# adaLN block, one core: output, projection and m by token, m through memory, gains folded into Wo

**Trace summary.** The page is one execution under the profiler, slowest core; times in us unless marked ns, Lnnn a source line. Parts: engine busy times, 40 slices in busy tenths (PEclk is TensorE's granted clock), DMA queues, the critical chain, the costliest instruction groups (busy, mean ns, idle before and its releaser), DMA issues.

```text
span 606.6 us, 7345 instructions
## 1 busy us (share of the span) xinstructions
PE 583.7 (96%) x2585; PEld 466.9 (77%) x2585; DVE 493.7 (81%) x843; ACT 397.9 (66%) x563; POOL 337.5 (56%) x260
## 2 busy tenths in 40 slices
PE   7979899999999999999999999999999999998995
PEld 6856787877778888788888887788888888887873
DVE  5698679989597988979798996979799798857266
ACT  4444868667566885766677685677768577567470
POOL 2672755837567473757558474755846474444350
PEclk9999999999999999999999999999999999999998
DMA  8412334354443435464354535334444543020000
GB/s 342 173 76 105 104 88 160 102 174 105 120 159 106 173 77 202 105 161 123 105 181 99 168 105 163 121 115 172 114 153 105 173 106 104 2 70 0 36 35 35
DMA packets 58420, 73.00 MB, mean 120 GB/s; under 512 B 40464, under 2 KB 40464, under 8 KB 58128
## 3 DMA queue, kind: packets, MB, share of 16 engines
q1 hardware_dynamic: 58096, 71.75, 38.9%
q10 hardware_dynamic: 288, 0.79, 0.4%
HBM read 50.34 MB, written 15.37 MB: 108 GB/s over the span
## 4 chain that ended last, share of the span: by engine, by line
PE 75%; DVE 15%; DMA 3%; POOL 3%; issue 2%; ACT 1%; SPq 0%; DVEq 0%; ACTq 0%
PE drive L1063 24%; PE fc_ps L1021 24%; PE pair L1021 22%; PE pair L1028 3%; DVE spikes L786 1%; POOL var_eps_y L410 1%; DVE stats_m L729 1%; DMA hidden_f<-w_mod 1%; DVE z_lo L839 1%; DVE state L794 1%; DVE stats_y L729 1%; DVE stats_x L729 1%; DVE by_token L775 1%; POOL sq_lo L419 1%; DVE x L803 1%
## 5 line engine op out<-in xcount | busy, mean ns | idle before, releaser
L419 POOL TENSOR_TENSOR sq_lo<-hidden_f,sq_hi 128x512 fp32r<-128x512 f32 x126 | 206.0, 1645 | 153.5 <-ACT sq_hi L542 153.5
L532 ACT ACTIVATE hidden_f<-fc_ps 128x512 f32<-128x512 f32 x128 | 75.2, 588 | 49.6 <-PE fc_ps L1021 49.1
L1063 PE MATMUL drive<-sq_hi,proj_hi 128*128 128x512 f32 x256 | 102.4, 400 | 4.7 <-DVE x L803 2.6
L1021 PE MATMUL fc_ps<-m_hi,fc_hi 128*128 128x512 f32 x256 | 101.7, 397 | 0.2 <-ACT m_hi L577 0.2
L1063 PE MATMUL drive<-sq_lo,proj_hi 128*128 128x512 f32 x256 | 101.5, 397 | 0.0
L1021 PE MATMUL fc_ps<-m_hi,fc_lo 128*128 128x512 f32 x256 | 101.5, 397 | 0.0
L1063 PE MATMUL drive<-sq_hi,proj_lo 128*128 128x512 f32 x256 | 101.5, 396 | 0.0
L542 ACT ACTIVATE sq_hi<-hidden_f 128x512 fp32r<-128x512 f32 x128 | 80.6, 630 | 3.7 <-DVE hidden_f L853 0.2
L1021 PE MATMUL fc_ps<-m_lo,fc_hi 128*128 128x512 f32 x256 | 81.0, 397 | 0.1
L538 ACT ACTIVATE hidden_f<-hidden_f 128x512 f32<-128x512 f32 x124 | 78.3, 633 | 3.9
L1021 PE MATMUL pair<-h_hi,qvg_hi 128*128 128x512 f32 x176 | 71.5, 406 | 0.8 <-DVE state L794 0.4
(11 more groups left out here) (126 smaller groups left out, 1046.7 us busy)
## 6 DMA issues: line engine op xcount, KB each, us to landing
xt<-x_tok SPq DMA_DIRECT2D x16, 512.0 KB, 5.4
xc<-x_ch SPq DMA_DIRECT2D x16, 512.0 KB, 6.9
out_ch<-x SPq DMA_DIRECT2D x15, 512.0 KB, 5.4
h<-x_ch SPq DMA_DIRECT2D x14, 512.0 KB, 6.2
rows_x<-stat_rows_x SPq DMA_DIRECT2D x14, 512.0 KB, 4.5
rows_m<-stat_rows_m SPq DMA_DIRECT2D x14, 512.0 KB, 3.9
y_planes<-by_token SPq DMA_DIRECT2D x13, 512.0 KB, 2.8
rows_y<-stat_rows_y SPq DMA_DIRECT2D x13, 512.0 KB, 4.5
```

The source lines that it names most:

```text
L419: nc.gpsimd.tensor_tensor(sq_lo[:, k, :], sq[:, k % SQ, :], sq_hi[:, k, :].bitcast(F32), ALU.subtract).then_inc(sq_lo_ready, 1)
L532: nc.scalar.activation(relu[:, k % RELU, :], half(fc_ps, k % 2), ACT.Relu).then_inc(relu_ready, 1)
L1021: last = nc.tensor.matmul(out, w[:, columns:columns + P], x, start=i == 0, stop=i == n - 1)
L1063: last = nc.tensor.matmul(half(drive, j), w[:, k, j * P:(j + 1) * P], x[:, k, :], start=k == 0 and i == 0, stop=k == F - 1 and i == 2)
```

**Timings so far.**

- time, median of 3 (lowest to highest): 609.12 us (604.92 to 610.16)
- profiled execution: its time, its span: 608.45 us, 606.6 us
- mean granted clock of TensorE: 0.996
- PE busy: 583.7 us, 96%, 2585 matmuls
- PE weight loads busy: 466.9 us, 77%
- DVE busy: 493.7 us, 81%
- ACT busy: 397.9 us, 66%
- POOL busy: 337.5 us, 56%
- chain that ended last: PE 75%, DVE 15%, DMA 3%, POOL 3%, issue 2%
- projection and hidden matmuls of 128x512: 256 of each of three passes, 397 ns each as recorded
- y as 16-bit planes to memory, back transposed: 2.8 us and 4.4 us from issue to landing

**Computes.**

```python
ga = (2 * (ga >= 0) - 1) * jnp.maximum(jnp.abs(ga), 0.25)    # [batch, channel], gb likewise
h = _layernorm(x) * (1 + ca) + sa
q, v = h @ Wq.T, h @ Wv.T
y = _layernorm(q * decay_scan(v)) * ln_gamma + ln_beta
x = x + ga * ((y * silu(h @ Wg.T)) @ Wo.T)
h = _layernorm(x) * (1 + cb) + sb                            # "m" in the kernel
drive = jnp.square(relu(h @ W_fc.T)) @ W_proj.T              # 1024 hidden units
# five steps of mem = 0.9 * mem + drive - reset; the share of steps that spike
x = x + gb * (spike count / 5)
```

**Modification.** The output product and the projection swap their operands: 128 tokens of z or of the squared hidden values become the stationary weights, and the 256 output channels of Wo or Wproj move, so that sums stand by token. x1, the residual x and the result are held and stored by token. The gain ga, which now lies along the free axis, is multiplied into Wo (on GpSimd, once for each batch, from a reloaded Wo); gb is a broadcast row, multiplied to the spike count. m is normalised by token, split in two 16-bit halves, written to memory, and read back transposed. The projection of a slot stands at its end, blocks 0 and 2 (one in each bank of `drive`) and then blocks 1 and 3; the last tile's goes block by block. GpSimd adds the scaled count to x1. `last_blocks`, `project_last`, `last_spikes`, the modulation sums and the initial loads are changed to match.

```diff
+            def m_to_memory(t):
+
+                n = t - FIRST["m"]
+                sp.wait_ge(m_halves_ready, 2 * n + 2)
+                wait(sp, m_in, 16 * n)
+                sp.dma_start(m_planes.rearrange("(c p j) d -> p c (j d)", p=P, j=2),
+                             m_halves.rearrange("p c j d -> p c (j d)")).then_inc(m_halves_out, 16)
+
+            def m_to_channels(t):
+
+                n = t - FIRST["m"]
+                sp.wait_ge(m_lo_ready, t)
+                sp.wait_ge(m_halves_out, 16 * n + 16)
+                sp.dma_start_transpose(m[:, :, :].bitcast(U16), m_planes).then_inc(m_in, 16)
...
+            def reload_wo(b):
+
+                sp.wait_ge(m_halves_ready, 2 * (PER_BATCH * (b - 1) + 1))
+                sp.dma_start(raw_wo, w_o_t).then_inc(wo_in, 16)
+                sp.wait_ge(wo_scaled, b)
+                sp.dma_start(ga_row[:, :], gains[0, b, :].partition_broadcast(P)).then_inc(ga_in, 16)
...
+            def upper_m(s):
+                wait(pool, planes_out, 16 * min(s + 1, NT - 1 - FIRST["y"]))
+                wait(pool, m_halves_out, 16 * (s + B - FIRST["m"]))
+                wait(pool, m_tok_ready, s + B + 1)
+                nc.gpsimd.tensor_copy(m_halves[:, :, 1, :], m_bits(1)).then_inc(m_halves_ready, 1)
+
+            def add_count(s, p):
+                t, r = s + E, (p + E) % RING
+                wait(pool, count_scaled, t + 1)
+                flat = "q a b -> q (a b)"
+                nc.gpsimd.tensor_tensor(x1[:, r, :, :].rearrange(flat), x1[:, r, :, :].rearrange(flat),
+                                        spikes[:, :, :].rearrange(flat), ALU.add).then_inc(result_ready, 1)
+
+            def last_blocks(p):
+
+                t, r = NT - 1, (p + E) % RING
+                for c in range(C - 1):
+                    mine = y[:, :, :].rearrange("p h t -> p (h t)")[:, c * D:(c + 1) * D]
+                    pool.wait_ge(spike_step, STEPS * (t + c + 1))
+                    nc.gpsimd.tensor_tensor(mine, mine, gb_row[:, :], ALU.mult).then_inc(tail_scaled, 1)
+                    pool.wait_ge(tail_scaled, c + 1)
+                    nc.gpsimd.tensor_tensor(x1[:, r, c, :], x1[:, r, c, :], mine, ALU.add).then_inc(result_ready, 1)
+
+            def wo_times_gain(b):
+                pool.wait_ge(wo_in, 16 * b + 16)
+                pool.wait_ge(ga_in, 16 * b + 16)
+                nc.gpsimd.tensor_tensor(raw_wo, raw_wo, over_blocks(ga_row, H),
+                                        ALU.mult).then_inc(wo_scaled, 1)
...
+            def wo_low(b):
+                pool.wait_ge(wo_hi_ready, b + 1)
+                nc.gpsimd.tensor_tensor(wo_lo[:, :, :], raw_wo, wo_hi[:, :, :].bitcast(F32), ALU.subtract)\
+                    .then_inc(wo_lo_ready, 1)
...
@@ gpsimd, slot(s, p), after low(s, 4) @@
+                if live(s, B) and not goes_back("m", s):
+                    upper_m(s)
+                if live(s, 0) and not ends(s):
+                    low(s, 5)
                 if live(s, A):
                     inverse_std("y", s + A)
-                if live(s, 0):
-                    low(s, 5)
                 if live(s, 0) and not ends(s):
                     for k in range(6, F):
                         low(s, k)
+                if ends(s):
+                    low(s, 5)
+                if live(s, E) and s < NT:
+                    add_count(s, p)
+                if s == NT:
+                    last_blocks(p)
+                if s % 2 == 0 and live(s, A):
+                    wo_times_gain(s // 2 + 1)
                 if live(s, S):
                     inverse_std("x", s + S)
+                if s % 2 == 0 and live(s, A):
+                    wo_low(s // 2 + 1)
...
+            def m_to_halves(s):
+                wait(act, planes_out, 16 * min(s + 1, NT - 1 - FIRST["y"]))
+                wait(act, m_halves_out, 16 * (s + B - FIRST["m"]))
+                wait(act, m_tok_ready, s + B + 1)
+                nc.scalar.activation(m_halves[:, :, 0, :], m_bits(0), ACT.Copy).then_inc(m_halves_ready, 1)
...
+            def normalise_m(s, p):
+
+                t = s + B
+                dve.wait_ge(rstd_ready["m"], t + 1)
+                wait(dve, m_halves_ready, 2 * (t - FIRST["m"]))
+                dve.wait_ge(wo_lo_ready, t // PER_BATCH + 1)
+                for c in range(C):
+                    last = nc.vector.scalar_tensor_tensor(
+                        m_tok[:, c, :], x1[:, (p + B) % RING, c, :], moments["m"][:, 0, c:c + 1],
+                        moments["m"][:, 1, c:c + 1].to_broadcast([P, D]), ALU.subtract, ALU.mult)
+                last.then_inc(m_tok_ready, 1)
...
+            def scale_count(s):
+                t = s + E
                 wait(dve, spike_step, STEPS * (t + 1))
-                for k in range(H):
-                    last = nc.vector.scalar_tensor_tensor(x1[:, r, k, :], half(drive, k),
-                                                          at(GAIN_B, k, s, p, E), x1[:, r, k, :],
-                                                          ALU.mult, ALU.add)
-                last.then_inc(result_ready, 1)
+                dve.wait_ge(gb_in, 16 * (t // PER_BATCH + 1))
+                nc.vector.tensor_tensor(count.rearrange("p (c d) -> p c d", c=C),
+                                        drive[:, :].rearrange("p (c d) -> p c d", c=C), over_blocks(gb_row),
+                                        ALU.mult).then_inc(count_scaled, 1)
 
             def attn_residual(s, p):
                 t, r, q = s + B, (p + B) % RING, (p + B) % 2
-                wait(dve, xc_in[q], 16 * (t // 2 + 1) if isinstance(t, int) else (t - q) * 8 + 16)
-                wait(dve, stored[q], 16 * (t // 2 - 1) if isinstance(t, int) else (t - q) * 8 - 16)
-                for k in range(H):
-                    wait(dve, attn_summed, H * t + k + 1)
-                    last = nc.vector.scalar_tensor_tensor(x1[:, r, k, :], half(o_sums(s), k),
-                                                          at(GAIN_A, k, s, p, B), xc[:, q, k, :],
-                                                          ALU.mult, ALU.add)
-                last.then_inc(x1_ready, 1)
+                wait(dve, xr_in[q], 16 * (t // 2 + 1))
+                wait(dve, stored[q], 16 * (t // 2 - 1))
+                wait(dve, attn_summed, H * t + H)
+                nc.vector.tensor_tensor(x1[:, r, :, :].rearrange("p c d -> p (c d)"), o_sums(s)[:, :],
+                                        xr[:, q, :, :].rearrange("p c d -> p (c d)"), ALU.add)\
+                    .then_inc(x1_ready, 1)
...
@@ vector, slot(s, p) @@
-                    spike_pass(s, 3)
                 if live(s, B):
                     attn_residual(s, p)
-                if live(s, E):
-                    spike_pass(s, 4)
-                if live(s, B):
                     stats_of("m", s, p)
                     stats_settled("m", s)
                     moments_of("m")
                 if live(s, E):
-                    last_residual(s, p)
+                    spike_pass(s, 3)
+                if live(s, B):
+                    normalise_m(s, p)
+                if live(s, E):
+                    spike_pass(s, 4)
+                    scale_count(s)
                 if ends(s):
                     last_hidden(s)
+                if live(s, A):
+                    stats_of("y", s, p)
+                    stats_settled("y", s)
+                    moments_of("y")
...
-            def project(s, k, halves=range(H)):
-                n = s * F + k
-                if k == 0:
-                    wait(pe, result_ready, s)
-                if ends(s) and k >= 6:
+            def block_product(out, c, weights, start, stop, low_ready=None):
+
+                for i, (x, w) in enumerate(weights):
+                    if low_ready and i == len(weights) * 2 // 3:
+                        wait(pe, *low_ready)
+                    last = nc.tensor.matmul(out[:, c * D:(c + 1) * D], x[:, c * P:(c + 1) * P], w,
+                                            start=start and i == 0, stop=stop and i == len(weights) - 1)
+                return last
+
+            def proj_passes(k):
+                return [(sq_hi[:, k, :], proj_hi[:, k, :]), (sq_hi[:, k, :], proj_lo[:, k, :]),
+                        (sq_lo[:, k, :], proj_hi[:, k, :])]
+
+            def project(s, first):
+
+                if first == 0:
+                    wait(pe, count_scaled, s)
+                for k in range(F):
+                    if first == 0:
+                        pe.wait_ge(sq_lo_ready, s * F + k + 1)
+                    for c in (first, first + 2):
+                        last = block_product(drive, c, proj_passes(k), k == 0, k == F - 1)
+                if first:
+                    last.then_inc(proj_done, 1)
...
             def attn_out(s, p):
+                wait(pe, wo_lo_ready, (s + B) // PER_BATCH + 1)
                 wait(pe, z_hi_ready, s + B + 1)
```

(85 more changed lines are left out.)

266 lines of the change are left out of this document (152 added, 114 removed).

**Forecast.** The prediction took TensorE to bound the steady slots: 609 us, plus 3 us for its stream and 16 us for waits on low parts, gave 628 us, shaded towards no wait to 620 us, range 600 to 645.

**Effect.** Change in run time: +6.7%.

The changed kernel takes 648.53 us (four runs, 647.9 to 648.81) against 608.53 us: a ratio of 1.0665, 95% interval 1.0615 to 1.0714. It is 40 us slower.

A forecast was written before the change was run, and what follows sets the result against it.

The forecast's parts named there:

- The sum itself: Whole run: 609 us before, plus 3 us for TensorE's stream and 16 us for waits, made 628 us, shaded to 620.
- TensorE bounds the steady slots: Steady slots: TensorE is busy 96% of the span, with largest waits under 15 us in all, so what it issues counts.
- 256 columns take an estimated 0.127 us: Projection and output matmuls: 120 of 256 columns at 0.127 us replace 60 of 512 at 0.234, adding 1.2 us a slot.
- +3 us in the sum: TensorE's stream: 1.2 us a slot added by halved matmuls, 1.0 us saved on transposes; net +0.2 us a slot.
- My schedule ends the seventh near 28.9 and the eighth near 30.4: GpSimd's last low parts, needed at 27.2 and 28.0: a wait up to 2.4 us a slot, some 1.1 us likely.
- The 16-bit copy of m: GpSimd, before the sixth low part: a new copy of about 2.0 us, as the one of y.
- GpSimd's and VectorE's other new work fits in the slot: Steady slots: the remaining added work on these two engines was taken to fit, with no term in the sum.
- The head loses about 2 us: Start of the run: about 2 us lost to the gain rows that travel through memory.
- The two terms for the head and the tail: Start and end of the run: about 2 us lost in the head, about 2 us won in the tail.
- The tail wins about 2 us: End of the run: about 2 us won by quarter-size steps.

**Why the prediction was wrong.**

The forecast was 620 us, 600 to 645, slower by over 1%; 648.53 us was measured. The direction was right, the size and part of the reasons were not. The sum itself had given 628 us and was shaded to 620 towards no wait, while the waits came in full. The main cause, as measured: TensorE's shorter stream runs into data that arrive too late in the slot. In a quiet slot TensorE has 0.9 us less to do and loses 3.15 us in gaps, 1.65 us at the first matmul of the projection, for the scaled spike count, and 1.5 us at its seventh and eighth chunks, for their low parts; the slot went from 34.7 to 36.96 us, and the 12 slots from 2 to 13 lost 21.4 of the 39.5 us of span. With the last spike pass and the scaled count put ahead of m's normalisation on VectorE, 10.4 of the 21.4 us came back. The head lost 7.2 us, slots 0 and 1 lost 4.8, slot 14 lost 4.5 and the end 1.6.

- "TensorE bounds the steady slots": it did before (420.9 us busy of 423.4 in slots 2 to 13). So a wait inside the projection had no slack to hide in: the changed slot is its 33.8 us of matmuls and the 3.15 us of gaps.
- "256 columns take an estimated 0.127 us": wrong. They took 0.1185 us, half of the 0.2335 us of 512. The step that failed gives each matmul a fixed part of some 0.02 us beside the moving of its columns; the two measured costs leave less than 0.004 us for it. The stream got 0.9 us a slot shorter, not 0.2 longer: +3 us in the sum should have been -14. This error points the other way from the rest, so by luck it made the forecast 17 us less wrong.
- "My schedule ends the seventh near 28.9 and the eighth near 30.4": measured 29.1 and 30.4 us into the slot (349.4 and 350.7 less 320.32), behind y's deviation on GpSimd as described. The mechanism held; it cost 1.5 us a slot, not the 1.1 us taken. The 16-bit copy of m had no part in it: it took 1.04 us, not 2.0, and GpSimd afterwards waited 1.78 us for y's moments, which VectorE had ready 25.6 us into the slot, as before the change (25.4).
- "GpSimd's and VectorE's other new work fits in the slot": this is the step that failed most. On VectorE m's normalisation stands ahead of the last spike pass and the scaled count, and brings 1.45 us of waiting and 2.70 us of work. What the projection waits for had been ready 19.9 us into the slot; it came at 23.9, against a need at 22.4, and 1.65 us a slot, some 23 us of the run, stand in the sum at nothing. The prediction added up VectorE's work and did not ask what stands ahead of the one result that TensorE wants. With the last spike pass alone put ahead of m's normalisation the kernel ran at 1.040 of before instead of 1.067, its even slots at 35.68 us; with the count ahead too, at 1.044 and 35.25 us, and no wait for the count was left.
- "The head loses about 2 us": it lost 7.2 us up to the first slot and 4.8 us more in the first two. TensorE waits 7.5 us for h, which GpSimd touches only after the gain rows (five instructions on 8 partitions, 35.6 to 41.7 us) and the low part of Wproj (4.5 us); the prediction had the gain rows' way through memory as the cost, and not GpSimd's order. After that wait the granted clock was half for 6.5 us, some 2.7 us more, and between 8 and 16 us it was 0.79 instead of 1.00, some 0.9 us more. Against these, TensorE came to the matmuls that want h 2.2 us earlier than before (44.0 against 46.2 us). With h put ahead of the gain rows and of Wproj the wait was 0.3 us and slot 0 began 2.8 us earlier, 0.9 of them the clock between 8 and 16 us, but the run was the same within its interval. The 4.8 us are mostly waits of the same kind: 1.65 us on low parts in slot 0, and in slot 1 3.5 us inside the projection and 2.0 us at the output product for z's data.
- The two terms for the head and the tail leave out slot 14, where TensorE turns the last m back: 3.5 us of waiting for m by token, and a mean granted clock of 0.90 in the slot (0.50 from 600 to 604 us). The slot lost 4.5 us, which no term of the sum has.
- "The tail wins about 2 us": from the start of slot 15 on, 1.6 us were lost. What takes them is open.

The two waits are not a debt that can be struck off alone. With the low parts put ahead of y's deviation their waits went, and the kernel took as long as the changed one, with a new wait for z and VectorE 2.9 us busier a slot. With the count ahead of m (1.044 of before) and, on top, the projection spread over the last hidden chunks as before, the waits on low parts went, but the even slots took 34.9 to 36.1 us instead of 35.25 (0.5 us of it are added matmuls that open the banks), and odd slots 38.2 us, as y's rows stood in the queue behind the reload of Wo and the gains; with y's rows first they took 36.4 us and the kernel 631.96 us, 1.041 of before.

So of the loss in the slots one part is shown by its own run: the order on VectorE in front of the count, 10.4 us of the 21.4. The place of the projection before GpSimd's last low parts makes a wait of 1.5 us that every trace of the projection at the slot's end shows, unless the low parts are moved, but neither way of taking it away gave time by itself. The queue's order is a limit that only shows once those waits are gone: y's rows put first gave 8.4 us in slots 2 to 13 of the kernel with the spread projection, which is 2.5 us below the one with the count ahead alone. That the parts sum to the whole was not shown: no kernel here came back to 609 us.

**What to carry to other kernels.**

When a product is moved to the end of a stage, write down for each of its operands the time at which it is wanted now, and walk the producing engine's queue up to that operand, waits included; the sum of the engine's work says nothing of it. Where an engine is busy 96% of the span, as TensorE here, work taken off it is given back by any arrival that is late by as much. And an instruction moved on GpSimd changed how long VectorE's took beside it (0.68 us against 1.19 us in the mean), so a reorder is read from both timelines.

**What the runs showed of the hardware.**

- Weight load and 256 moving fp32r columns: one start each 0.1185 us, in 52 steps in a row, as against 0.2335 us at 512 and 0.12 us for transposes of 128 columns. So at 256 columns the load adds less than 0.004 us. The transposes, which are plain float32, cost as much with half the columns; what sets that no run here separates. The Trainium skill, page "TensorE: Matmul & The Clock Gate", section "Back-to-back issue gap", gives 81 ns at 128 and 131 ns at 512 columns for a stream; this trace has 123 and 234 ns with float32 and fp32r, so the measurement decides here.
- VectorE's subtraction and product of 128x512 f32 with two operands in SBUF took 680 and 701 ns in the mean of the changed kernel, and 1195 and 1173 ns where GpSimd's last two low parts had been put ahead of y's deviation and so beside them; almost every single one took either 0.68 or 1.77 us. The low part of h went from 1358 to 2042 ns. Who starts first matters. The changed kernel:

```profile
350.41 1.39 DVE L981 TENSOR_TENSOR h_lo<-h,h_hi 128x1024 fp32r<-128x1024 f32 x1 [0.35 <-ACT h_hi L715]
350.68 3.39 POOL L501 TENSOR_TENSOR x<-x,spikes 128x1024 f32<-128x1024 f32 x1
```

The kernel with the low parts moved:

```profile
354.91 2.41 POOL L501 TENSOR_TENSOR x<-x,spikes 128x1024 f32<-128x1024 f32 x1
356.15 2.25 DVE L981 TENSOR_TENSOR h_lo<-h,h_hi 128x1024 fp32r<-128x1024 f32 x1 [0.34 <-ACT h_hi L715]
```

The one that came second took some 0.9 to 1.0 us longer: 3.39 against 2.41 us for GpSimd, 2.25 against 1.39 for VectorE. The Trainium skill, page "SBUF — State Buffer", section "SBUF: two separate sides", says that the pair of ports which the two share is an exclusive lock, held for a whole instruction, also against a VectorE instruction with two SBUF inputs where GpSimd's reads SBUF. These rows agree with it; no run here took the lock alone.
- m by token, four instructions of 128x256, took 2.70 us where one of GpSimd's low parts ran beside 1.2 us of it, and 1.70 us where one ran beside 0.2 us (in the kernel with the spread projection).
- TensorE's clock fell in the long wait in the head of the changed kernel. The columns are the stretch, its length, busy time and count of PE, PEld, DVE, ACT and POOL, granted clock, DMA share, GB/s:

```profile
44.00:51.50 7.50, 0.02 (x2) 0.01 (x1) 3.87 (x17) 2.57 (x3) 4.72 (x3) 0.76 0.00 0
51.50:58.00 6.50, 6.13 (x14) 4.35 (x15) 2.80 (x6) 0.00 (x0) 4.75 (x5) 0.50 0.45 158
58.00:63.00 5.00, 4.49 (x29) 3.71 (x27) 3.02 (x6) 2.66 (x4) 0.00 (x0) 0.99 0.33 113
```

TensorE stood still for nearly all of 7.5 us, and the next 6.5 us were granted 0.50 of full speed, 1.2 instead of 2.4 GHz. Matmuls of 512 columns started 0.43 us apart instead of 0.2335, which over some 14 of them is 2.7 us. The same shows in slot 14: after 3.5 us of standing still, 600 to 604 us were granted 0.50. With the count put ahead of m the same wait of 3.5 us was not followed by it (1.00 throughout slot 14), and the slot took 30.35 instead of 33.7 us. What made the difference is not shown; slots around a long wait are compared with the clock beside them.
- Small work on 8 partitions is not small on GpSimd: 8x256 f32 instructions took 0.84 to 1.82 us each in the head.
